# An eight-core kernel of a gated two-layer block: first straight transfers from ScalarE, another order in the sync queue, and the second batch's value products among the first scores

## The chip, the cores and the metric

The kernel runs on all 8 cores of one Trainium2 chip. Each core computes 2 of the 16 batches, and no core talks to another. The metric is the device time of the slowest core, in microseconds (us). The profile is one execution, recorded on all eight cores; the rows below are those of the slowest one, core 7, unless a group says otherwise.

## The reference

The block has four stages on x (16 x 256 rows of 512), with ctx of the same shape. The third stage, a cross attention with 16 heads of 16 channels, is the one that the change touches:

```python
x = x + tanh(g_xattn[0]) * L0_xattn(ctx, ctx, layernorm(x))      # long convolution of k*v, gated by q
x = x + tanh(g_ffn[0])   * L0_ffn(layernorm(x))                   # shared expert + top 2 of 8 experts
x = x + tanh(g_xattn[1]) * L1_xattn(layernorm(x), ctx, mask)      # 16 heads of 16 channels
x = x + tanh(g_ffn[1])   * L1_ffn(x's layernorm)                  # 4 experts by row

q = einsum('oc,bct->bot', Wq, target) + bq      # k, v the same, from ctx
dot = einsum('bhdt,bhds->bhts', q, k) / 4
dot = mask * dot - (1 - mask) * 1e6
out = einsum('bhts,bhds->bhdt', softmax(dot) * mask, v)
```

## The kernel before

**Stages.** `mix_phase` computes the convolution, `moe_phase` the experts, `attention_phase` the cross attention, `ffn_phase` the last experts. Each stage writes one instruction list per engine, and semaphores tie the lists together. The instruction orders are written out by hand. All bulk transfers of the attention are issued by the sync engine (SP), in one in-order list.

**Attention.** A unit is a pair of heads; there are 16 (`UNITS`), 8 per batch. For each pair TensorE makes every score twice. One counter n runs over 16 x 8 + 19 steps (L1393). At step n TensorE makes score product n (L1407, 128 x 512, into one of the three banks `psS`), of which VectorE takes the row maxima (L1441). From step 19 on (`BEHIND`) it also makes exponent product n - 19 (L1367, into one of three banks `psB`), which ScalarE turns into exponentials (L1307). Between the two, the eight maxima columns of a pair are turned into rows by TensorE (`turn_maxima`, L1336, at the third step of the next pair), copied by ScalarE (`maxima`, L1257, the tile `mrow`) and sent by SP into one more row of the pair's operand (`maxima_in`, L1056). The first exponent product of a pair waits for that transfer (`max_in`, L1364). After every fourth exponent product from the third pair on, eight products (L1326) multiply the exponentials with the values.

**Operands.** A pair's queries and keys lie in one of six rooms of `att_qk` (`SLOTS`), 52 rows each. They get there through DRAM: `spill` (L109) writes the split high and low parts of a 128-row projection to `att_lay` in three 256 KB transfers per (batch, side, half), and `fill` (L1047) reads a pair's 208 KB per side back. Only the queries of pair 0 take a short way: six 32 KB transfers straight from `q_hi` and `q_lo` (`straight`, L1074), issued by SP. `fill_in` counts what has landed for a room; the first score of a pair waits for it (L1402).

**Start of the attention.** The queries of the first batch are projected by TensorE (`project`, L829), biased and masked by VectorE (L933), rounded to `q_hi` by ScalarE (L750, `phi_ok`), and `q_lo` follows on VectorE (L938, `plo_ok`). The value products of batch 0 (L824) and of batch 1 (L1388, two calls of `project_values`, 12 products of 256 columns each) come before the query products of batch 1 (L1392), which wait for the last low parts from GpSimd (`zlo2_ok`, L674). Then the scores begin.

**SP's list in the loop.** For each pair e SP goes through exponent products 0, 2, 4 and 6 (L1146, by `b_ok`). At 0 it sends the maxima of pair e + 1. At 0 and 4 it fills one side of pair e + 5, and in the remaining places it issues one load of the last stage's weights (`load`, 28 in all, 256 KB each). For four of the eight head groups the softmax denominators go a way through DRAM: `denominators`, `factors`, `repeated` (a 256 KB transfer that repeats four rows over 128 partitions, L1121) and `store` (four transfers of 32 KB, L1128).

## Time and profile before

| what | value |
|---|---|
| median of 3 runs | 430.28 us (426.75 to 442.4) |
| profiled execution | 428.02 us, span of its slowest core 426.0 us |
| spans of the eight cores | 417.3 to 426.0 us |
| PE, DVE, ACT, POOL busy on core 7 | 365.6, 280.4, 180.5, 180.5 us |
| mean rate of the transfers | 141 GB/s |

The device time of the profiled execution is 2.0 us above its span. The attention covers about 245 to 371 us of the span. In the chain of work that ended last, the transfer `att_qk<-att_mrow` (the maxima) holds 5.6% of the span.

### The profile page before, as it was taken

What the parts mean: (1) busy time and instruction counts of PE and PEld (TensorE: products, weight loads), DVE (VectorE), ACT (ScalarE), POOL (GpSimd) and SP (SyncE); (2) the same over time, 40 slices, a digit from 0 to 9 for tenths busy, and PEclk for the clock granted to TensorE, in tenths of its full rate; (3) what the DMA queues carried; (4) which work ended last, traced back from release to release, by engine and by line L of the source; (5) the groups of instructions that cost most, each with busy time, mean ns of one, the idle gap of its engine ahead of it and who ended that gap; (6) DMA issues with size and microseconds to landing.
All of it is one profiled execution on the core that took longest, in us unless ns stands there. A gap on an engine that the chain in (4) does not pass through costs nothing.

```text
span 426.0 us, 5306 instructions; the slowest of 8 cores (417.3 to 426.0 us)
## 1 busy us (share of the span) xinstructions
PE 365.6 (86%) x1696; PEld 263.6 (62%) x1696; DVE 280.4 (66%) x472; ACT 180.5 (42%) x320; POOL 180.5 (42%) x161
## 2 busy tenths in 40 slices
PE   0596759586999999999999977999989997849896
PEld 0485648474788888888888834654444443247785
DVE  3689998887743637073545678687777761787672
ACT  2252401025422424240341455667766665815370
POOL 4568878944900563031220571001441772372631
PEclk9997988697899999999999988699999998979999
DMA  6999984332294475630051177155556762172231
GB/s 146 177 225 257 231 207 97 77 149 74 83 363 103 119 207 139 200 98 0 15 153 75 45 210 227 49 173 137 133 170 169 167 186 63 25 283 92 107 148 51
DMA packets 25718, 59.95 MB, mean 141 GB/s; under 512 B 4701, under 2 KB 4957, under 8 KB 24919
## 3 DMA queue, kind: packets, MB, share of 16 engines
q1 hardware_dynamic: 23819, 54.79, 45.8%
q10 hardware_dynamic: 1872, 4.82, 3.9%
q8 instruction: 14, 0.23, 0.2%
q14 instruction: 13, 0.11, 0.1%
HBM read 50.23 MB, written 9.08 MB: 139 GB/s over the span
## 4 chain that ended last, share of the span: by engine, by line
PE 59%; DMA 7%; DVE 6%; ACT 2%; issue 1%; SPq 1%; ACTq 0%; DVEq 0%
PE att_psS L1407 7%; PE att_psB L1367 7%; DMA att_qk<-att_mrow 6%; PE att_psO L1326 5%; PE moe_psD L764 4%; PE moe_psD L765 4%; PE moe_psD L766 4%; PE moe_psG L764 3%; PE moe_psU L764 3%; PE moe_psG L765 3%; PE moe_psU L766 3%; PE moe_psU L765 3%; PE moe_psG L766 3%; DVE ffn_gu_lo L1677 1%; PE att_psS L1326 1%
## 5 line engine op out<-in xcount | busy, mean ns | idle before, releaser
L1441 DVE TENSOR_REDUCE att_nmax<-att_psS 128x1 f32<-128x512 f32 x128 | 79.9, 681 | 26.9 <-PE att_psS L1407 26.9
L1307 ACT ACTIVATE att_pt<-att_psB 128x512 f32<-128x512 f32 x128 | 68.9, 596 | 36.8 <-PE att_psB L1367 27.9
L385 PE MATMUL mix_psY<-mix_kv,mix_skew 128*128 128x288 f32 (+3 forms) x256 | 51.9, 364 | 15.2 <-DMA mix_skew<-taps_pad 9.8
L1367 PE MATMUL att_psB<-att_qk 128*128 128x512 f32 x128 | 54.1, 432 | 7.9 <-DMA att_qk<-att_mrow 7.3
L1407 PE MATMUL att_psS<-att_qk 128*128 128x512 f32 x128 | 58.3, 471 | 2.8 <-DMA att_qk<-att_lay 2.1
L385 PEld LDWEIGHTS mix_psY<-mix_kv,mix_skew 128*128 128x128 f32 x256 | 45.9, 216 | 21.5 <-issue 13.4
L667 POOL TENSOR_TENSOR moe_hid<-moe_hid,cwb 128x512 f32<-128x512 f32 x12 | 19.0, 1589 | 76.9 <-DVE moe_hid L892 53.3
L1407 PEld LDWEIGHTS att_psS<-att_qk 128*128 128x128 f32 x128 | 26.1, 205 | 33.0 <-DVE att_nmax L1441 25.1
L892 DVE TENSOR_TENSOR moe_hid<-moe_psU,moe_act_g 128x512 f32<-128x512 f32 x15 | 10.4, 691 | 50.5 <-issue 29.8
L1367 PEld LDWEIGHTS att_psB<-att_qk 128*128 128x128 f32 x128 | 25.3, 200 | 21.9 <-DMA att_qk<-att_mrow 9.2
L281 POOL TENSOR_TENSOR mix_zs<-mix_z 128x352 f32<-128x352 f32 x32 | 31.5, 990 | 16.8 <-DVE mix_z L484 16.7
L723 ACT ACTIVATE moe_act_g<-moe_psG 128x512 f32<-128x512 f32 x15 | 9.0, 599 | 59.9 <-PE moe_psG L766 59.9
L1326 PE MATMUL att_psO<-att_pt,att_va 128*32 128x512 f32 x224 | 29.6, 604 | 0.7 <-ACT att_pt L1307 0.5
L1213 POOL TENSOR_TENSOR att_yo<-att_osb,mbc 128x512 f32<-128x512 f32 x4 | 5.1, 1283 | 47.4 <-ACT att_osb L1266 30.9
L1529 POOL TENSOR_TENSOR ffn_dn_lo<-ffn_dn_raw,ffn_dn_hi 128x512 fp32r<-128x512 f32 x12 | 17.3, 1460 | 13.1 <-ACT ffn_dn_hi L1560 13.1
L493 DVE TENSOR_TENSOR mix_zq<-mix_zs 128x176 f32<-128x176 f32 x32 | 19.8, 624 | 0.0
L357 ACT ACTIVATE mix_oc<-mix_o 128x256 f32<-128x256 f32 x8 | 3.3, 413 | 38.5 <-DVE mix_o L502 38.5
L765 PE MATMUL moe_psD<-moe_dn_lo,moe_h_hi 128*128 128x512 f32 x48 | 19.2, 399 | 0.0
L764 PE MATMUL moe_psD<-moe_dn_hi,moe_h_hi 128*128 128x512 f32 x48 | 18.9, 394 | 0.0
L766 PE MATMUL moe_psD<-moe_dn_hi,moe_h_lo 128*128 128x512 f32 x48 | 18.8, 392 | 0.0
L479 DVE TENSOR_TENSOR mix_z<-mix_psY,mix_qq 128x256 f32<-128x256 f32 x32 | 13.3, 415 | 8.1 <-PE mix_psY L385 6.2
L407 PE MATMUL mix_psQ<-ident,mix_xn 128*128 128x128 f32 x24 | 5.5, 378 | 13.6 <-DVE mix_xn L465 13.6
(281 smaller groups left out, 850.1 us busy)
## 6 DMA issues: line engine op xcount, KB each, us to landing
mix_skew<-taps_pad SPq DMA_DIRECT2D x32, 256.0 KB, 6.1
att_qk<-att_lay SPq DMA_DIRECT2D x31, 208.0 KB
gu_raw<-in_moe_gu SPq DMA_DIRECT2D x4, 1536.0 KB, 7.7
ffn_gu_raw<-in_ffn_gu SPq DMA_DIRECT2D x16, 256.0 KB, 3.9
ffn_gu_raw<-in_ffn_gu SPq DMA_DIRECT2D x8, 512.0 KB, 5.1
moe_dn_raw<-in_moe_dn SPq DMA_DIRECT2D x5, 768.0 KB, 5.2
cwb<-cw_rows SPq DMA_DIRECT2D x12, 256.0 KB
att_lay<-moe_k_hi SPq DMA_DIRECT2D x8, 256.0 KB, 7.3
```

Of the source, the lines that this page charges most:

```text
L281: pool.tensor_tensor(zs[:, h % RING], z[:, h % RING, :, 0:4, :], z[:, h % RING, :, 4:8, :], ALU.add).then_inc(half_ok, 1)
L385: mm = pe.matmul(psY[h % 4][:, lag * PAIRS:LB * PAIRS], skew[:, h % SKEWS, lag * P:(lag + 1) * P], kv[:, g % 2, h % QUAD, 0:LB - lag, :].r ...
L493: dve.tensor_tensor(zq[:, g % 2, i], zs[:, h % RING, :, 0:2, :], zs[:, h % RING, :, 2:4, :], ALU.add).then_inc(sum_ok, 1)
L667: pool.tensor_tensor(hid[:, j % 2, :], hid[:, j % 2, :], cwb[:, u % 2, c, :], ALU.mult).then_inc(hid2_ok, 1)
L764: pe.matmul(o, w_hi, x_hi, start=first, stop=False)
L765: pe.matmul(o, w_hi, x_lo, start=False, stop=False)
L766: return pe.matmul(o, w_lo, x_hi, start=False, stop=last)
L1307: act.activation(pt[:, e % PTS, k, j, :], psB[(8 * e + i) % 3][:], ACT.Exp).then_inc(exp_ok, 1)
L1326: mm = pe.matmul(psOut(g)[2 * HD * h:2 * HD * (h + 1), :], va[:, b, k, h0 + h, :], pt[:, (2 * g + h // 2) % PTS, k, h % 2, :], start=(k == ...
L1367: pe.matmul(psB[n % 3][:], room(e)[:, 1, j, k * P:(k + 1) * P], room(e)[:, 0, j, :], start=True, stop=True).then_inc(b_ok, 1)
L1407: pe.matmul(psS[n % 3][:], room(u)[:, 0, j, k * P:(k + 1) * P], room(u)[:, 1, j, :], start=True, stop=True).then_inc(s_ok, 1)
L1441: dve.tensor_reduce(nmax[:, u % 2, j, k:k + 1], psS[n % 3][:], AX.X, ALU.max, negate=True).then_inc(max_ok, 1)
```

## The change

Four edits. (1) ScalarE issues the four straight transfers of `q_hi`, after its instructions for the second pair of normalised rows; SP issues the two high spills of the same half ahead of the low straight transfers, and the low spill after them. (2) Ahead of the loop SP fills only pair 4; pair 5 is filled in pair 0 of the loop, and the spills of the second batch's queries (six transfers) go into pair 0, at exponent products 2 and 4. (3) In the loop both sides of pair e + 5 are filled at exponent product 0, behind the maxima, and the loads all go at product 2: two per pair, one in a pair that also repeats the factors, then 3, 2, 4 and 4 in pairs 11 to 14. (4) The second batch's value products are issued at steps 8 and 13 of the scores, into banks `psB0` and `psB1`, and ScalarE copies them out behind the first maxima.

```diff
@@ moe scalar
             part_high(2)
             part_high(3)
+            m["first_queries"](act)
             raw_values(1)
             queries_high(1)
@@ attention_phase
-            psQ, psV = (psO, psM), (psS[2], psB[0])
+            psQ, psV = (psO, psM), (psB[0], psB[1])
+        def straight(eng, head, row, part):
+            eng.dma_start(room(0)[row * HD:(row + 1) * HD, 0, head, :].bitcast(F32), part[head:P:AH // KC, 0, :].bitcast(F32)).then_inc(fill_in[0], 16)
+        def first_queries(act):
+            act.wait_ge(zeros_ok[0], 1)
+            act.wait_ge(s["phi_ok"], 1)
+            for head in range(2):
+                for row in (0, 2):
+                    straight(act, head, row, m["q_hi"])
@@ sync
             sp.wait_ge(s["phi_ok"], 1)
-            for head in range(2):
-                for row in (0, 2):
-                    straight(head, row, m["q_hi"])
+            spill(sp, lay, s, m["q_hi"], m["q_lo"], 0, 0, 0, rows=(0, 2))
             sp.wait_ge(s["plo_ok"], 1)
             for head in range(2):
-                straight(head, 1, m["q_lo"])
-            spill(sp, lay, s, m["q_hi"], m["q_lo"], 0, 0, 0)
+                straight(sp, head, 1, m["q_lo"])
+            spill(sp, lay, s, m["q_hi"], m["q_lo"], 0, 0, 0, rows=(1,))
...
             maxima_in(sp, 0)
-            for u in range(SLOTS - FIRST, SLOTS):
-                for side in (keys, queries):
-                    fill(sp, u, side)
-            for j in range(KC):
-                sp.wait_ge(qlo_ok, j + 1)
-                spill(sp, lay, s, m["q_hi"], m["q_lo"], 1, 0, j)
+            for side in (keys, queries):
+                fill(sp, SLOTS - FIRST, side)
...
             for e in range(UNITS):
+                turned = e % 2 == 0 and 3 <= e // 2 < BY_DMA + 3
                 for i in (0, 2, 4, 6):
                     sp.wait_ge(b_ok, 8 * e + i + 1)
                     if i == 0 and e + 1 < UNITS:
                         maxima_in(sp, e + 1)
-                    if i == 0 and e % 2 == 0 and 3 <= e // 2 < BY_DMA + 3:
+                    if i == 0 and turned:
                         factors(e // 2 - 3)
+                    if i == 0 and e + SLOTS - 1 < UNITS:
+                        for side in (keys, queries):
+                            fill(sp, e + SLOTS - 1, side)
+                    if e == 0 and i in (2, 4):
+                        j = i // 2 - 1
+                        sp.wait_ge(qlo_ok, j + 1)
+                        spill(sp, lay, s, m["q_hi"], m["q_lo"], 1, 0, j)
                     if i == 2 and e % 2 == 0 and 2 <= e // 2 < BY_DMA + 2:
                         denominators(e // 2 - 2)
-                    if i == 4 and e % 2 == 0 and 3 <= e // 2 < BY_DMA + 3:
+                    if i == 2 and e >= 2:
+                        fills = e + SLOTS - 1 < UNITS
+                        for _ in range(2 if fills and not turned else 1 if fills else 2 if turned else 3 if e < 13 else 4):
+                            if n == 0:
+                                for j in range(KC):
+                                    sp.wait_ge(s["lay_out"][1, 0, j], 16 * 3)
+                            if n < FE + 6 * LB:
+                                load(n)
+                                n += 1
+                    if i == 4 and turned:
                         repeated(e // 2 - 3)
                     if i == 2 and e % 2 == 1 and 4 <= e // 2 < BY_DMA + 4:
                         store(e // 2 - 4)
-                    if i in (0, 4) and 0 < e < UNITS - SLOTS + 1:
-                        fill(sp, e - 1 + SLOTS, keys if i == 0 else queries)
-                    elif e >= 2 and n < FE + 6 * LB:
-                        (the same load, one in each remaining place)
@@ scalar
-            act.wait_ge(s["rows2_out"][1], 16 * KC)
-            for r in range(2):
-                act.wait_ge(vpiece_ok, r + 1)
-                act.activation(m["x"][:, KC + r], psV[r][:], ACT.Copy).then_inc(vraw_ok, 1)
...
             maxima(0)
+            (the same four lines)
@@ tensor
-            for r in range(2):
-                project_values(pe, psV[r], m, 1, r).then_inc(vpiece_ok, 1)
...
-                if n == 2:
-                    pe.wait_ge(vraw_ok, 1)
+                if n in (8, 13):
+                    pe.wait_ge(s["projm_ok"], 1)
+                    project_values(pe, psV[n // 13], m, 1, n // 13).then_inc(vpiece_ok, 1)
```

## Rows read from the trace of the kernel before

**Rows 1.** Spans and granted clock of two of the eight cores

```profile
core 5: 422.7 us, clock 0.948
...
core 7: 426.0 us, clock 0.940
```

**Rows 2.** Who waited for maxima transfers: core 7, then core 5 (total us, times)

```profile
PEld att_psB L1367: 9.2, 4
...
PEld att_psB L1367: 6.7, 5
```

**Rows 3.** Timeline of weight loads, core 5 (265.57) and core 7: start, busy, [idle before, releaser]

```profile
265.57 0.19 PEld L1367 LDWEIGHTS att_psB<-att_qk 128*128 128x128 f32 x1 [1.11 <-DMA att_qk<-att_mrow]
...
251.79 0.30 PEld L1407 LDWEIGHTS att_psS<-att_qk 128*128 128x128 f32 x2 [2.43 <-DMA att_qk<-att_lay]
266.57 0.29 PEld L1367 LDWEIGHTS att_psB<-att_qk 128*128 128x128 f32 x1 [3.61 <-DMA att_qk<-att_mrow]
313.68 0.19 PEld L1367 LDWEIGHTS att_psB<-att_qk 128*128 128x128 f32 x1 [1.61 <-DMA att_qk<-att_mrow]
...
353.86 0.30 PEld L1367 LDWEIGHTS att_psB<-att_qk 128*128 128x128 f32 x2 [3.30 <-DMA att_qk<-att_mrow]
```

**Rows 4.** Chain that ended last: start, us, transfers from issue to landing

```profile
244.96 3.27 DMA att_lay<-gu_hi
...
248.29 3.46 DMA att_qk<-att_lay
...
261.60 4.93 DMA att_qk<-att_mrow
...
347.71 6.11 DMA att_qk<-att_mrow
```

**Rows 5.** Timeline of SP's issues, core 7, start of the attention

```profile
238.91 3.54 SPq L1074 DMA_DIRECT2D att_qk<-gu_hi  x4
...
254.00 2.99 SPq L1047 DMA_DIRECT2D att_qk<-att_lay  x4
...
260.79 0.70 SPq L109 DMA_DIRECT2D att_lay<-gu_hi  x1
```

**Rows 6.** Timeline of all engines, core 7, start of the attention

```profile
239.47 2.65 POOL L674 TENSOR_TENSOR zlo<-cwb,zhi 128x512 fp32r<-128x512 f32 x2 [1.53 <-ACT zhi L741]
...
239.97 0.28 PE L129 MATMUL att_psS<-w_hi,cr_hi 128*128 128x256 f32 x1
...
242.85 0.40 PE L118 MATMUL att_psO<-zhi,w_hi 128*128 128x512 f32 x1
...
246.04 4.87 DVE L1441 TENSOR_REDUCE att_nmax<-att_psS 128x1 f32<-128x512 f32 x8 [3.37 <-PE att_psS L1407]
...
258.58 0.63 PE L1367 MATMUL att_psB<-att_qk 128*128 128x512 f32 x1
```

**Rows 7.** Stretches of core 7: PE, PEld, DVE, ACT, POOL busy, clock, DMA share, GB/s

```profile
253.00:259.00 6.00, 6.00 (x12) 3.17 (x12) 6.00 (x12) 2.09 (x6) 4.65 (x5) 0.50 0.76 209
...
266.60:272.30 5.70, 5.70 (x14) 4.25 (x15) 3.66 (x6) 3.58 (x6) 0.00 (x0) 0.50 0.16 42
...
258.60:265.30 6.70, 4.67 (x18) 2.70 (x16) 5.91 (x10) 4.43 (x9) 0.00 (x0) 0.96 0.87 280
303.00:313.60 10.60, 9.39 (x51) 4.52 (x49) 8.24 (x14) 6.62 (x14) 3.94 (x4) 1.00 0.69 186
347.00:353.80 6.80, 4.38 (x25) 1.44 (x23) 2.23 (x4) 3.65 (x8) 6.64 (x6) 1.00 0.60 174
```

**Rows 8.** Timeline of SP's issues, core 7, in pairs 6 and 12

```profile
303.60 0.56 SPq L1121 DMA_DIRECT2D att_rec<-att_rec_rows  x1
...
346.01 0.59 SPq L1121 DMA_DIRECT2D att_rec<-att_rec_rows  x1
346.64 0.97 SPq L1135 DMA_DIRECT2D ffn_x<-rows  x2
```

**Rows 9.** Timeline of all engines, core 7: first use of the loaded rows

```profile
369.08 2.99 POOL L1521 TENSOR_TENSOR ffn_x<-ffn_x,ffn_xa 64x512 f32<-64x512 f32 x2 [14.66 <-DMA ffn_xa<-att_yo]
```

12 lines of the change are left out of this document (5 added, 7 removed).

## The prediction, on record before the result

> **What bounds the kernel now.** I read the cores first, then the chain of work that ended last, then the waits of the attention, and at last the timelines around each wait. The profiled execution took 428.0 us with a span of 426.0 us on core 7; the other cores lie between 417.3 and that, core 5 at 422.7 [rows 1], so a gain has to come on all of them. The median of the runs shown, 430.3 us, is 0.5% above this execution; the sum below is made against 428.0.
>
> In the attention TensorE is nearly always at work, and what interrupts it is one transfer: the 4 KB row of maxima. Weight loads of exponent products waited 9.2 us for it on core 7 and 6.7 us on core 5 [rows 2]. On core 7 there are four waits, at the first exponent product of pair 1 (3.61 us), of pair 8 (1.61) and of pair 14 (3.30) [rows 3], and the rest to 9.2, 0.7, at pair 12. The transfer carries almost nothing, yet takes 4.93 us before pair 1 and 6.11 before pair 14 [rows 4]. What stands ahead of it in SP's list explains that: before pair 1, four fills and six spills, 2.4 MB issued from 254.0 to 261.5 [rows 5]; before pair 14, the repeated factors and two row loads, 768 KB from 346.0 on [rows 8]. So it waits for bulk bytes. A smaller wait of the same kind is the first score product of pair 1, 2.43 us late [rows 3], because the last spill of the first half and the fill that reads it back run 3.27 and 3.46 us one after the other [rows 4].
>
> **Edit 1, straight transfers on ScalarE.** SP spends 3.54 us on issuing the four high ones, from 238.91 [rows 5]. Without them the two high spills go at once, 0.6 us each like its other issues; the two low straight transfers and the low spill follow, the latter at about 241.5 instead of 244.96. With 3.27 us to land it is there at 244.8, and pair 1's fill at 245.0 + 3.46 = 248.5, not 251.75. Step 8 needs it at about 250, so the 2.43 us wait goes, with 1.5 us to spare. ScalarE pays: its four issues take at most the 3.5 us that they took on SP, no row shows them on ScalarE. Behind them wait the copy of batch 0's second value half and the rounding of the second half of the queries. That copy is wanted at score step 1 (about 245.6), and it would end by 244.1; the rounding feeds spills that nobody awaits before pair 4. So I count nothing, 0.5 us at the upper end. The straight transfers now share the transfer engines with two spills, 512 KB or 2.4 us at 209 GB/s [rows 7]; issued by 243.4 at the latest, the time of the last one before, they land when those landed, before 245.6.
> The Trainium skill (DMA: Bandwidth & Descriptors, Issuing engines are not separate DMA queues) says that issuing from a second engine saves only the sequencer's time, since all run on the same 16 engines. By that rule the edit brings SP's 3.5 us and no earlier landing of the straight ones, which is the sum as it stands.
>
> **Edit 4, value products among the scores.** The 24 products run from 239.97 to 242.85, 0.12 us apart. Taking them away does not bring 2.9 us, since the query products behind them also need GpSimd's low parts, done at 239.47 + 2.65 = 242.12 [rows 6]. So the queries start 0.7 us earlier, and the first score product comes at 244.9 to 245.6 (now 245.6, 0.4 ahead of the first reduction at 246.04 [rows 6]); I take 245.2. Twelve products at step 8 take 1.45 us. VectorE is the pace there, 4.87 us for eight reductions [rows 6], 0.61 each, and TensorE is three banks ahead, so 1.8 us are covered; 0.25 is left for the late start. The twelve at step 13 cost the same at full clock, 1.2 us at the 0.50 of the stretch that follows now [rows 7]; I take 0.4. Their copies by ScalarE come behind the first maxima and end before the first exponential has its input.
> The product of step 8 starts now at 251.8 and the first exponent product at 258.58 [rows 3, 6], 6.8 us later. After: 245.2 + 4.9 + 0.2 = 250.3, then 6.8 and 0.4: 257.5. **Gain 1.1 us**, from 0 to 1.9.
>
> **Edit 2, spills of batch 1 behind the maxima of pair 1.** Now these maxima wait for SP to issue the six spills, and then for their bytes. After, they go as soon as the first exponent product is done, with an almost empty queue; eight steps (4.6 us) are enough. The 3.61 us go, and with them what follows: after the stall the granted clock is 0.50 and seven steps take 5.7 us [rows 7], 1.4 more than at VectorE's 0.61. But the six spills and pair 5's fills (1.95 MB) now stand ahead of the maxima of pair 2. They begin to move 2.5 us after the first exponent product; at 280 GB/s [rows 7] they are done at 9.5, and the maxima land at about 10, wanted at 9.5 to 9.8. I give back 0.5 us (0 at best, 3 at the 209 GB/s of the stretch before). **Gain 3.6 - 0.5 + 1.4 = 4.5 us on core 7**; on core 5, where that wait is 1.11 [rows 3], 0.6 and nothing for the clock.
>
> **Edit 3, fills at product 0, loads at product 2.** The bytes of a plain pair stay, 928 KB. What changes is how long before the next maxima the last of them is issued. Now a fill and a load go at products 4 and 6, right ahead of it, in pair 6 behind the 256 KB of repeated factors at 303.60 [rows 8]. After, only the factors come later than product 2. 464 KB less in the last 3 us is 2.5 us at the 186 GB/s of that stretch [rows 7]; the waits of pairs 8 and 12 are 1.6 and 0.7. Before pair 14 the factors go at 346.01 and the two row loads, 512 KB, behind them [rows 8]; after, nothing stands between factors and maxima, which at 174 GB/s [rows 7] is 2.9 us of the 3.3. Of the 5.6 us on core 7 I take 4.6 (82%), of the 5.6 on core 5 as well (0 at the low end). The last loads end one pair later; the first reader of the rows comes at 369 [rows 9], some 14 us after pair 14 begins, so that is hidden, and costs nothing up to a delay of some 8 us. The number of SP's issues stays.
>
> **Sum.** Core 7: 1.1 + 4.5 + 4.6 = 10.2, span 415.8. Core 5: 1.1 + 0.6 + 4.6 = 6.3, span 416.4. The slowest is near 416.5, and 2.0 us around it make **418.5 us**, 2.2% under 428.0.
>
> **Rivals.**
> A. *The repeated factors hold the maxima, not the order (0.20).* For it: they are the one bulk transfer that stays behind product 2, they read only four rows, and in both stretches the transfer engines are busy for only 0.69 and 0.60 of the time while transfers queue, against 0.87 before pair 1 [rows 7]. Against it: the longest wait, at pair 1, has no factors ahead, and pair 12 has them with 0.7 us. Then pairs 8, 12 and 14 keep their waits: 418.5 + 4.6 = 423.1.
> The Trainium skill (DMA: Bandwidth & Descriptors, Why a DMA increments its semaphore by 16 and not by 1) says that a transfer is split over as many engines as divide the outer sizes of both sides; four source rows would give four engines with 64 KB each. By that rule this rival is what happens, 423.1; no row here shows single engines.
> B. *The stall moves from pair 1 to pair 2 (0.15).* The same 1.5 MB of spills have to pass between two maxima. At 209 GB/s [rows 7] the maxima of pair 2 are 3 us late and the clock falls as it does now: 3 + 1.4 - 0.5 = 3.9 come back, 422.4. Against it: the last 6.7 us of these bytes moved at 280.
> C. *The clock, slower than before (0.05).* Without the values TensorE has a gap of 2.2 us ahead of the query products. Gaps of 2.4 and 3.6 us [rows 3] were followed by 0.50 [rows 7]. At half clock the 12 query products cost 2.8 us more (0.23 each), the 24 value products 2.9, and each pair 16 x 0.23 = 3.7. With start and one pair the gain of 9.5 is gone; from two on the kernel is slower, 431.6. Against it: dense work stands on both sides of the gap, and the clock was back at 0.96 when exponent products joined the scores [rows 7].
> The forecast has 0.55, its own range is 415 to 421.5; better than that 0.05.
>
> **How the numbers follow.** Two per cent, about what a measurement of this kernel can tell from no change, is 419.4 against 428.0 and 421.7 against the median. Most of the forecast's own range (0.48) lies under that, with the 0.05 better and 0.03 of A and B: faster 0.56. The rest of the forecast, of A and B, and a fifth of C are within 2%: 0.40. Slower 0.04. The range is 414 to 426: it takes in A and B; both together (427) and C are left out.
>
> **What would show it.** Right: no weight load of an exponent product waits over 1 us for the maxima, except perhaps at pair 2; the first score product of pair 1 without a wait; the first exponent product about 1 us earlier; clock 1.00 from pair 1 to 2. Wrong: waits at pairs 8 and 14 as now (A); 3 us at pair 2 (B); 0.50 in the query products (C). If the first score product comes later than 245.6, edit 1 or 4 costs where I count a gain.

## The result, and the profile after

| | kernel before | changed kernel |
|---|---|---|
| median | 428.99 us (19 runs) | 424.58 us (19 runs) |
| ratio | | 0.9913, 95% interval 0.989 to 0.9935 |
| profiled execution | 428.0 us | 423.2 us |
| spans of the eight cores | 417.3 to 426.0 us | 411.8 to 421.4 us |

The change gains 0.9%. I forecast 2.2% against the execution profiled before, and 418.5 us. In some executions the cores of one die run at a lower granted clock and the time is longer; all ratios, here and below, leave those out. The changed kernel, its fastest and its slowest core and the slowest of before (columns as in [rows 1]):

```profile
core 2: 411.8 us, clock 0.954
...
core 4: 421.4 us, clock 0.943
...
core 7: 413.0 us, clock 0.963
```

Core 7, the slowest before, is 13 us faster; core 4 takes its place, and is 1.3 us slower than it was before. So the slowest core of two profiles is no fair pair, and I take the means over eight cores beside it. All these times come from the starts in the trace of four kinds of instruction: the first query product of the first batch (L118), the exponent products (L1367 before, L1382 after) and the products that turn the result back into rows. The time of a pair runs from the weight load of its first exponent product to that of the next pair's, so a wait at the start of pair 8 is in the time of pair 7.

| stretch, us | before, mean | after, mean | before, core 7 | after, core 4 | forecast, core 7 |
|---|---|---|---|---|---|
| start to first query product | 233.9 | 233.4 | 235.7 | 236.1 | same |
| to first exponent product | 22.8 | 21.8 | 22.4 | 22.8 | -1.1 |
| pairs 0 to 6 | 44.8 | 42.5 | 47.6 | 42.3 | -4.5 |
| pairs 7 to 14 | 57.0 | 54.0 | 57.2 | 54.1 | -4.6 |
| the rest | 63.6 | 64.3 | 63.0 | 66.1 | same |
| span | 422.1 | 416.0 | 426.0 | 421.4 | -10.2 |

The profiled execution flatters the changed kernel. Over the 16 runs behind its ratio the mean span of the eight cores has a median of 417.9 us, not 416.0; the kernel before has 422.2 over 19 runs beside e1 to e4, and 422.1 in its profile. So 4.3 us of the 6.1 between the two columns of means are usual, and a second profile of the changed kernel (e13) has 417.5 us, with 55.0 in pairs 7 to 14.

Waits of core 4, then of core 7, in the changed kernel; columns: engine, tile and line that waited, releaser, total us, times, longest. They answer to [rows 2].

```profile
PEld att_psB L1382 <- DMA att_qk<-att_mrow: 4.4, 5, 1.8
...
PEld att_psB L1382 <- DMA att_qk<-att_mrow: 5.1, 5, 1.5
```

They were 9.2 us on core 7. On the mean of the eight cores these totals go from 8.2 to 4.2 us, and the cores differ more than I had allowed for: 2.0 us on core 5, 5.6 on core 3. Where it is left, the timeline of core 4's weight loads shows; it answers to [rows 3].

```profile
268.96 0.19 PEld L1382 LDWEIGHTS att_psB<-att_qk 128*128 128x128 f32 x1 [0.41 <-DMA att_qk<-att_mrow]
...
308.11 0.19 PEld L1382 LDWEIGHTS att_psB<-att_qk 128*128 128x128 f32 x1 [0.60 <-DMA att_qk<-att_mrow]
...
322.22 0.19 PEld L1382 LDWEIGHTS att_psB<-att_qk 128*128 128x128 f32 x1 [1.77 <-DMA att_qk<-att_mrow]
...
335.34 0.19 PEld L1382 LDWEIGHTS att_psB<-att_qk 128*128 128x128 f32 x1 [0.76 <-DMA att_qk<-att_mrow]
...
347.22 0.19 PEld L1382 LDWEIGHTS att_psB<-att_qk 128*128 128x128 f32 x1 [0.86 <-DMA att_qk<-att_mrow]
```

Pair 1 has no wait any more, pair 2 has 0.41 us. The other four stand at the starts of pairs 8, 10, 12 and 14, and these are the pairs whose maxima are the next thing that SP sends behind the repeated factors. The chain of core 4 has the transfers themselves, from issue to landing, as [rows 4]:

```profile
265.85 3.06 DMA att_qk<-att_mrow
...
301.94 6.13 DMA att_qk<-att_mrow
...
314.86 7.32 DMA att_qk<-att_mrow
...
329.88 5.42 DMA att_qk<-att_mrow
```

The same 4 KB row takes 3.06 us at pair 2, and 5.4 to 7.3 us behind the factors; the fourth such transfer, at 342.56, is not in the chain and takes 4.6 us. For pairs 4 to 6, with neither spills nor factors ahead, it is 2.0 us on the mean of the eight cores.

The trace also keeps an event for each share of a transfer that lands, and these events tell more than the total. A transfer of maxima lands in eight shares. Of the one issued at 301.94 four land 1.70 to 1.78 us after the issue, and the other four after 5.42 to 6.13. Over all 32 transfers of maxima that go next behind the factors (four on each core) the fourth share lands after 3.7 us in the kernel before and 1.8 us in the changed one, and the eighth, for which TensorE waits, after 6.3 and 5.6 us. The change has brought half of each row in early and the last share hardly at all. The factors' own transfer lands in four shares. (Both have one more event, about 1 us after the issue and before any of these.)

SP's issues and GpSimd's use of the factors on core 4:

```profile
299.30 0.57 SPq L1127 DMA_DIRECT2D att_rec<-att_rec_rows  x1
301.94 0.67 SPq L1071 DMA_DIRECT2D att_qk<-att_mrow  x1
...
307.99 1.29 POOL L1234 TENSOR_TENSOR att_yo<-att_yo,att_rec 128x512 f32<-128x512 f32 x1 [7.60 <-DMA att_rec<-att_rec_rows]
...
327.82 1.29 POOL L1234 TENSOR_TENSOR att_yo<-att_yo,att_rec 128x512 f32<-128x512 f32 x1
...
329.19 0.58 SPq L1127 DMA_DIRECT2D att_rec<-att_rec_rows  x1
329.88 0.68 SPq L1071 DMA_DIRECT2D att_qk<-att_mrow  x1
```

The factors go out at 299.30 and GpSimd can use them at 307.99, 8.7 us later, for 256 KB. This is one of the slow ones: the four on core 4 land after 8.6, 9.8, 5.9 and 5.1 us, and the mean over all cores is 7.1. A load carries as much, and its median is 5.2 to 5.4 us in this stretch. And in a later group SP issues the factors only at 329.19, when GpSimd's product before them (327.82, `y_ok`, for which `repeated` waits) has ended, so that factors and maxima leave together.

### The profile page after: what moved, and what is told of

Its sections match the earlier page's. It is cut to its first block, busy times and chain, and to the rows that moved or that the text cites. A ratio compares the mean times of both kernels' runs of the same rounds, so it can differ in the third digit from the quotient of the medians.

```text
span 421.4 us, 5311 instructions; the slowest of 8 cores (411.8 to 421.4 us)
## 1 busy us (share of the span) xinstructions
PE 364.4 (86%) x1696; PEld 262.6 (62%) x1696; DVE 282.6 (67%) x472; ACT 180.5 (43%) x320; POOL 180.7 (43%) x161
## 4 chain that ended last, share of the span: by engine, by line
PE 60%; DVE 7%; DMA 5%; issue 1%; ACT 1%; POOL 0%; ACTq 0%; DVEq 0%
PE att_psB L1382 6%; PE att_psS L1421 6%; DMA att_qk<-att_mrow 5%; PE att_psO L1341 5%; PE moe_psD L765 4%; PE moe_psD L766 4%; PE moe_psD L767 4%; PE moe_psG L765 3%; PE moe_psU L765 3%; PE moe_psG L766 3%; PE moe_psU L767 3%; PE moe_psG L767 3%; PE moe_psU L766 3%; DVE att_nmax L1455 2%; DVE ffn_gu_lo L1691 2%
## 5 line engine op out<-in xcount | busy, mean ns | idle before, releaser
L1455 DVE TENSOR_REDUCE att_nmax<-att_psS 128x1 f32<-128x512 f32 x128 | 79.7, 683 | 21.2 <-PE att_psS L1421 21.2
L385 PE MATMUL mix_psY<-mix_kv,mix_skew 128*128 128x288 f32 (+3 forms) x256 | 53.4, 373 | 13.3 <-DMA mix_skew<-taps_pad 8.9
L385 PEld LDWEIGHTS mix_psY<-mix_kv,mix_skew 128*128 128x128 f32 x256 | 47.2, 222 | 19.8 <-issue 9.0
L1421 PE MATMUL att_psS<-att_qk 128*128 128x512 f32 x128 | 55.7, 442 | 1.3 <-DVE att_nmax L1455 0.7
L1382 PE MATMUL att_psB<-att_qk 128*128 128x512 f32 x128 | 51.7, 411 | 3.1 <-DMA att_qk<-att_mrow 2.2
L667 POOL TENSOR_TENSOR moe_hid<-moe_hid,cwb 128x512 f32<-128x512 f32 x12 | 19.0, 1591 | 76.9 <-DVE moe_hid L893 54.2
L1421 PEld LDWEIGHTS att_psS<-att_qk 128*128 128x128 f32 x128 | 23.8, 187 | 32.7 <-DVE att_nmax L1455 27.4
L1382 PEld LDWEIGHTS att_psB<-att_qk 128*128 128x128 f32 x128 | 23.9, 188 | 15.1 <-ACT att_pt L1322 7.5
L1543 POOL TENSOR_TENSOR ffn_dn_lo<-ffn_dn_raw,ffn_dn_hi 128x512 fp32r<-128x512 f32 x12 | 18.2, 1542 | 13.7 <-ACT ffn_dn_hi L1574 13.7
L1691 DVE TENSOR_TENSOR ffn_gu_lo<-ffn_gu_raw,ffn_gu_hi 128x1024 fp32r<-128x1024 f32 x12 | 18.2, 1544 | 0.4 <-ACT ffn_gu_hi L1561 0.3
```

What stands on the lines that cost most here:

```text
L385: mm = pe.matmul(psY[h % 4][:, lag * PAIRS:LB * PAIRS], skew[:, h % SKEWS, lag * P:(lag + 1) * P], kv[:, g % 2, h % QUAD, 0:LB - lag, :].r ...
L1382: pe.matmul(psB[n % 3][:], room(e)[:, 1, j, k * P:(k + 1) * P], room(e)[:, 0, j, :], start=True, stop=True).then_inc(b_ok, 1)
L1421: pe.matmul(psS[n % 3][:], room(u)[:, 0, j, k * P:(k + 1) * P], room(u)[:, 1, j, :], start=True, stop=True).then_inc(s_ok, 1)
L1455: dve.tensor_reduce(nmax[:, u % 2, j, k:k + 1], psS[n % 3][:], AX.X, ALU.max, negate=True).then_inc(max_ok, 1)
L1691: dve.tensor_tensor(part("gu_lo", e)[:, k, :], raw("gu", e)[:, k, :], part("gu_hi", e)[:, k, :], ALU.subtract).then_inc(gulo_ok, 1)
```

## The experiments

All kernels in one table, where e9 repeats e5 and e13 the changed kernel; p7-14 is the time of pairs 7 to 14, mean and range over the eight cores of the profiled execution; "first exponent" is counted from the first query product. The stretches are means of one execution each, and the changed kernel's two profiles differ by 1.0 us in p7-14, so smaller steps in them say little.

| kernel | median, us | ratio to before | first exponent | pairs 0-6 | p7-14 |
|---|---|---|---|---|---|
| before | 428.99 | 1 | 22.8 | 44.8 | 57.0 (54.2-60.1) |
| changed | 424.58 | 0.9913 (0.989-0.9935) | 21.8 | 42.5 | 54.0 (52.7-56.5) |
| e1 without edit 1 | 424.64 | 0.9902 (0.9864-0.9941) | 22.9 | 42.9 | 55.0 (52.5-57.5) |
| e2 without edit 4 | 424.39 | 0.9894 (0.9864-0.9925) | 21.6 | 43.2 | |
| e3 without edit 3 | 426.13 | 0.9949 (0.9918-0.9979) | 22.1 | 42.6 | 57.3 (54.4-60.5) |
| e4 factors behind maxima | 428.33 | 1.0001 (0.9975-1.0027) | 22.1 | 42.6 | 57.9 (56.3-60.2) |
| e5 factors in four | 417.7, 417.9 | | 21.5 | 42.5 | 52.5 (52.5-52.5) |
| e6 a quarter of the factors | | | 21.7 | 42.7 | 52.6 (52.5-53.4) |
| e7 e4 with loads moved | 425.4, 424.1 | | 21.7 | 42.6 | 55.8 (52.7-58.2) |
| e8 half of edit 4 | | | 21.2 | | |
| e9 as e5 | 422.99 | 0.9819 (0.9768-0.987) | 22.5 | 42.7 | 52.5 (52.5-52.5) |
| e10 factors from one row | 421.5 | | 22.3 | 42.6 | 52.7 (52.5-53.6) |
| e11 before, factors in four | 425.03 | 0.9864 (0.981-0.9919) | 22.4 | 44.6 | 52.6 (52.5-53.0) |
| e12 e9 without edit 3 | 423.78 | 0.9827 (0.9755-0.9899) | 22.3 | 42.6 | 52.9 (52.5-53.7) |
| e13 changed, again | 424.78 | 0.9914 (0.9881-0.9946) | 21.8 | 42.7 | 55.0 (52.5-57.6) |
| e14 e9 and e8 | 419.64 | 0.979 (0.9748-0.9831) | 21.8 | 42.9 | 52.5 (52.5-52.5) |
| e15 e9 without edit 4 | 419.96 | 0.9797 (0.9755-0.9838) | 21.6 | 43.1 | 52.5 (52.5-52.5) |
| e16 before, edit 2, factors in four | 422.29 | 0.9841 (0.9795-0.9888) | 23.0 | 42.9 | 53.1 (52.5-56.0) |

e1 to e4 ran on one chip, e5 to e8 on a second, e9 to e12 on a third, e13 to e16 on a fourth. e5 to e8 and e10 have no ratio; e5, e7 and e10 show single times, and of e6 and e8 I use stretches of the attention alone. Nor does e2's profiled execution serve for the later pairs.

### One edit taken back at a time

**e1**, edit 1 taken back:

```diff
-            m["first_queries"](act)
...
-            spill(sp, lay, s, m["q_hi"], m["q_lo"], 0, 0, 0, rows=(0, 2))
+            for head in range(2):
+                for row in (0, 2):
+                    straight(sp, head, row, m["q_hi"])
...
-            spill(sp, lay, s, m["q_hi"], m["q_lo"], 0, 0, 0, rows=(1,))
+            spill(sp, lay, s, m["q_hi"], m["q_lo"], 0, 0, 0)
```

> The changed kernel with edit 1 undone: SP issues all six straight transfers, then the three spills. Base: the changed kernel, 424.6 us median, mean of its core spans 416.0 in the profile. My theory: edit 1 is what removes the wait at the first score of pair 1; without it that wait of about 2 us is back, partly under the value products at step 8, so the first exponent product comes 1 us later and the time is 1 us higher (425.6). The clock's drop in the query products (two cores of eight in the profile) stays, since the gap of 2.1 us there stays. Rival: edit 1 costs what it brings, since ScalarE's issues take 2.7 us: then no change within 0.5 us.

The first exponent product goes back to 22.9 us, where before has it; the total does not move by anything the interval can tell (0.9902 against 0.9913). The wait that I expected at the first score of pair 1 is only 0 to 0.8 us, 0.3 on the mean. A larger one stands where I expected none, at the very first score, which waits 0.8 to 1.2 us for the low straight transfers on six of the eight cores. Core 0 of e1, first the one and then the other:

```profile
242.26 0.53 PEld L1422 LDWEIGHTS att_psS<-att_qk 128*128 128x128 f32 x3 [1.01 <-DMA att_qk<-gu_lo]
...
248.05 0.30 PEld L1422 LDWEIGHTS att_psS<-att_qk 128*128 128x128 f32 x2 [0.39 <-DMA att_qk<-att_lay]
```

**e2**, edit 4 taken back: both value products of the second batch ahead of the query products again, in their old banks.

```diff
-            psQ, psV = (psO, psM), (psB[0], psB[1])
+            psQ, psV = (psO, psM), (psS[2], psB[0])
...
+            for r in range(2):
+                project_values(pe, psV[r], m, 1, r).then_inc(vpiece_ok, 1)
             pe.wait_ge(s["x2_ok"], T)
...
-                if n in (8, 13):
-                    pe.wait_ge(s["projm_ok"], 1)
-                    project_values(pe, psV[n // 13], m, 1, n // 13).then_inc(vpiece_ok, 1)
...
```

> The changed kernel with edit 4 undone: all 24 value products of batch 1 stand ahead of the query products again. Theory (the gap before the query products costs clock on some cores): with TensorE busy through, no core shows 0.50 in the query products, the first score comes 9.9 us after the first query product on every core (now 9.4 on most, 10.8 on two), no product at steps 8 and 13; first exponent product 0.5 us later on the cores without the drop and 1 us earlier on those with it. Time of the slowest core 0 to 1 us lower than 424.6. Rival (edit 4 is a plain gain): 1 us higher, 425.6.

The first exponent product comes at 21.6 us, not later but 0.2 us earlier than in the changed kernel, and the ratio is the same. Edit 4 brings nothing that these runs can tell. The low clock comes back with the values in front (4.5 us of it before the first exponent product on the mean, against 0.9), but it lies under VectorE's reductions and costs little there: the first exponent product comes at 21.4 to 21.5 us on the cores with some 1 us of it and at 21.6 to 21.7 on those with over 6.

**e3**, fills and loads at their old places in the loop, edits 1, 2 and 4 kept:

```diff
-                    if i == 0 and e + SLOTS - 1 < UNITS:
+                    if i == 0 and e == 0:
...
+                    if i in (0, 4) and 0 < e < UNITS - SLOTS + 1:
+                        fill(sp, e - 1 + SLOTS, keys if i == 0 else queries)
+                    elif e >= 2 and n < FE + 6 * LB:
...
+                        load(n)
```

> The changed kernel with the fills and loads of the loop from pair 1 on in their old places (one each at products 0, 2, 4 and 6); pair 0 keeps the new order. Theory (order behind product 2 matters a little, the factors matter more): the waits for maxima at pairs 7 to 15 rise from about 3.6 us a core to the old 5.6, the time by 2 us, 426.6. Rival (only start and pair 0 gave the gain): no change within 0.5 us, 424.6.

Pairs 7 to 14 take 57.3 us, as in the kernel before. So the 3 us of these pairs come from edit 3, and its size on the mean is 2.3 to 3.3 us (against 55.0 in e13 and 54.0), not 4.6. The maxima behind the factors land as in the kernel before again, the fourth share after 3.6 us and the eighth after 6.3. The ratio, 0.9949, goes the same way, though its interval overlaps that of the changed kernel.

### What holds the maxima

**e4**, the factors issued behind the maxima of the next pair instead of ahead of them:

```diff
                     if i == 0 and e + 1 < UNITS:
                         maxima_in(sp, e + 1)
+                    if i == 0 and e % 2 == 1 and 3 <= e // 2 < BY_DMA + 3:
+                        repeated(e // 2 - 3)
...
-                    if i == 4 and turned:
-                        repeated(e // 2 - 3)
```

> The changed kernel with the repeated factors (the 256 KB transfer, and SP's wait for GpSimd's earlier product ahead of it) moved from product 4 of an even pair to product 0 of the next pair, behind that pair's maxima. Theory (the factors, and SP's wait ahead of them, hold the maxima that follow): the waits at pairs 8, 10, 12 and 14 go, about 3.5 us a core, clock stays 1.00 to the last pair; 421.3 us. Rival (bulk bytes in general): the waits halve at most, 423 to 424.6. A second rival: the later factors delay the last outputs and the gain is lost in the last stage.

A miss: the time is that of the kernel before. Pairs 7 to 9 are free of waits, but pair 10 takes 9.1 us instead of 6.7, pair 12 7.7 instead of 6.7 and pair 14 9.7 instead of 8.1 on the mean (6.7 and 8.1 are e5's, without a wait). The chain and the issues of core 4 show what stood ahead of the next maxima:

```profile
318.30 7.56 DMA att_qk<-att_mrow
```

```profile
312.22 0.57 SPq L1127 DMA_DIRECT2D att_rec<-att_rec_rows  x1
312.89 0.85 SPq L1048 DMA_DIRECT2D att_qk<-att_lay  x2
313.80 0.91 SPq L1145 DMA_DIRECT2D ffn_gu_raw<-in_ffn_gu  x2
314.75 2.73 SPq L1134 DMA_DIRECT2D ffn_xa<-att_yo  x4
318.30 0.66 SPq L1071 DMA_DIRECT2D att_qk<-att_mrow  x1
```

1.3 MB in 6 us, factors and four stores among them, and the maxima took 7.56 us although the factors had gone 6 us earlier. Two readings were left: too many bytes in this pair, or factors that occupy few transfer engines for long. The landing events speak for the second: of this transfer four shares land by 1.77 us, and the other four from 6.44 us on. The next kernels were to part the two.

**e5**, the same bytes of factors in four transfers, one for each head, in the changed kernel:

```diff
-                sp.dma_start(rec[:], bass.AP(tensor=rec_rows.tensor, offset=0, ap=[[L, GH], [0, 2 * HD], [1, L]])).then_inc(rec_in, 16)
+                for h in range(GH):
+                    sp.dma_start(rec[2 * HD * h:2 * HD * (h + 1)], bass.AP(tensor=rec_rows.tensor, offset=h * L, ap=[[0, 2 * HD], [1, L]])).then_inc(rec_in, 16)
... (and the waits for rec_in count four transfers for each group)
```

> The changed kernel with the transfer of the repeated factors (256 KB to 128 partitions) split into four of 32 partitions each; the bytes are the same. Few-engines theory (a single transfer in this form runs on few of the 16 engines and holds the short transfer of the maxima behind it there): the factors land in about a third of the 7 to 9 us seen now, the waits for maxima in pairs 7 to 14 (mean 4.2 us a core) go below 2, total about 422. Bytes theory (fills, loads, factors and stores share one throughput of 180 to 220 GB/s, and the maxima come behind whatever was issued in the 5 us before them): the factors land as late as before, waits 3.5 to 5 us, and SP issues three more transfers, total 424.5 to 426.

Pairs 7 to 14 take 52.5 us, on every one of the eight cores, and the eighth share of the maxima behind the factors lands after 2.2 us instead of 5.6. The times were 417.7 and 417.9 us. The view of the tile `att_mrow` on core 4, e5:

```profile
who waited for it (us, times):
  PEld att_psB L1383: 0.9, 1
  PE att_psB L1383: 0.5, 1
```

One wait is left, at pair 2 (the chain has it as 3.23 us from 263.72). The same tile in the changed kernel has 4.4 us in five waits and 2.2 in three more. And of the tile `att_rec` on core 4, e5:

```profile
  POOL att_yo L1235: 4.1, 1
...
DMA to landing us min/median/max: 2.0/2.9/4.0
```

**e6**, only a quarter of the factors' bytes, for groups 1 to 3:

```diff
+                if g == 0:
                     sp.dma_start(rec[:], bass.AP(tensor=rec_rows.tensor, offset=0, ap=[[L, GH], [0, 2 * HD], [1, L]])).then_inc(rec_in, 16)
+                else:
+                    sp.dma_start(rec[0:2 * HD], bass.AP(tensor=rec_rows.tensor, offset=0, ap=[[0, 2 * HD], [1, L]])).then_inc(rec_in, 16)
```

> The changed kernel with the repeated factors of groups 1 to 3 cut to the first 32 partitions (64 KB instead of 256 KB; the other three heads of these groups are scaled by the factors of group 0, so this part of the output is not the reference's). If the factors' transfer holds the maxima, by its bytes or its engines: pairs 8, 10, 12 lose their waits, pairs 7 to 14 fall from 54.0 to 51.5 us on the mean, total about 422. If the loads and stores hold them: pairs 7 to 14 stay at 53.5 to 54.5, total 424 to 425. If it is mostly the wait for GpSimd's product that makes the issue late (factors and maxima issued together at 329 and 341 us on core 4): pairs 8 and 10 improve, pairs 12 and 14 do not, about 423.5.

Pairs 9 to 14 are at e5's times on all cores. Only the start of pair 8 still waits, on single cores (pair 7 takes 7.7 us instead of 6.2 on core 1): it is the one behind group 0, whose factors are the full transfer there. So it is not the loads and stores that hold the maxima, but the factors. Whether by their bytes or by their form e6 does not tell: it cuts the bytes to a quarter, and its source has an outer size of 32 instead of 4.

**e7**, e4 with the bytes level (two loads in even pairs, one in odd ones from pair 6 on):

```diff
-                        for _ in range(2 if fills and not turned else 1 if fills else 2 if turned else 3 if e < 13 else 4):
+                        for _ in range(2 if fills and turned else 1 if fills and 2 * (BY_DMA + 3) > e > 6 else 2 if fills else 3 if turned else 2 if e < 13 else 4):
```

> The factors behind the maxima in the next odd pair, as in e4, but from pair 6 on two loads in the even pairs and one in the odd ones, so that each pair carries 0.93 to 1.06 MB instead of 0.67 and 1.31. Bytes theory: e4 missed because fills, two loads, the factors and four stores of an odd pair (1.31 MB in 6.2 us) went ahead of the maxima of pair 10; with the bytes level pair 10 falls from 9.1 to below 7 us, pairs 7 to 14 from 57.9 to 54 or less, total 423 to 425. If e4's stall is a lateness in the chain of GpSimd's products and stores and not in bytes: pair 10 stays above 8.5 us and the total at 427 to 429.

Between the two: pair 10 takes 8.4 us instead of 9.1, pairs 7 to 14 take 55.8 instead of 57.9, and scatter from 52.7 to 58.2. Taking one load of 256 KB out of the 1.3 MB ahead of these maxima helps a little and does not remove the wait.

**e10**, one transfer as in the changed kernel, the same 256 KB, but all 128 partitions read one row:

```diff
-                sp.dma_start(rec[:], bass.AP(tensor=rec_rows.tensor, offset=0, ap=[[L, GH], [0, 2 * HD], [1, L]])).then_inc(rec_in, 16)
+                sp.dma_start(rec[:], bass.AP(tensor=rec_rows.tensor, offset=0, ap=[[0, P], [1, L]])).then_inc(rec_in, 16)
```

> The changed kernel with the repeated factors as one transfer of 256 KB as now, but all 128 partitions read the row of head 0 (three of four heads are scaled by the wrong factors, so the output is not the reference's): one issue, the same bytes, and the outer size of the source is 128 instead of 4. If the number of engines goes by the outer sizes of both sides: it behaves as the split into four does, factors land within 4 us, pairs 7 to 14 take 52.5 us, total 417.5 to 418.5. If cutting the transfer into four is what helped (shorter pieces between which the maxima pass): pairs 7 to 14 stay at 53.5 to 54.5, total 424 to 425.

This parts what e5 left together. Neither the number of transfers nor the bytes are changed, only the outer size of the source, from 4 to 128, and pairs 7 to 14 take 52.7 us. It also reads one row of DRAM instead of four, but so many rows e5 still read, with the same effect. Core 4 of e10, SP and GpSimd:

```profile
296.58 0.37 SPq L1127 DMA_DIRECT2D att_rec<-att_rec_rows  x1
```

```profile
301.12 1.29 POOL L1234 TENSOR_TENSOR att_yo<-att_yo,att_rec 128x512 f32<-128x512 f32 x1 [2.37 <-DMA att_rec<-att_rec_rows]
```

256 KB are usable 4.5 us after the issue, where the changed kernel needed 8.7; over all cores and groups the factors land after 4.5 us instead of 7.1. The issue itself takes SP 0.37 us instead of 0.57. A small wait is left on three cores (pair 9 takes 7.6 us instead of 6.2 on core 1). The Trainium skill (DMA: Bandwidth & Descriptors, Why a DMA increments its semaphore by 16 and not by 1) has the rule: a transfer takes the largest number of engines up to 16 that divides the outer size of both sides. By that rule the factors ran on 4 engines (source 4 rows, target 128 partitions), those of e5 and e10 on 16. The runs agree with it, and so do the landing events: the factors land in 4 shares in the kernel before and in the changed one, and in 16 in e10 and in each of e5's transfers. The events name no engine, so that the late half of the maxima comes by the four engines that carry the factors is read from the numbers alone: four shares of eight are late as long as the factors land in four, and in e10 the eighth follows the fourth by 0.5 us (2.8 and 2.3 us on the mean). An estimate that goes with it: 186 GB/s [rows 7] over 16 engines are 11.6 for one, and a quarter of 256 KB at that takes 5.6 us; spread over all of them it takes 1.4. The difference is 4.2 us. Measured it is 8.7 - 4.5 for this group on core 4, but 7.1 - 4.5 = 2.6 on the mean, so the estimate is too large.

**e9**, e5 once more, for its ratio.

> The kernel of e5 once more, for its ratio to the kernel before. Few-engines theory: total 417.5 to 418.5, ratio 0.974 to 0.976; pairs 7 to 14 take 52.5 us on all eight cores, as in e5. If e5's profile was a lucky execution: pairs 7 to 14 scatter again between 52.5 and 57 over the cores, total above 420.

0.9819, less of a gain than the two times of e5 had promised. The stretch is as in e5, 52.5 us on all eight cores, so that part was no luck. The rest was luck in part: on this chip the first stages took 236.1 us on the mean (233.3 in e5), and five cores of eight had the low clock in the query products, one in e5.

**e11**, the kernel before, with nothing but the split of e5.

> The kernel before with nothing but the factors' transfer split into four. If few engines are the whole cause of the waits of pairs 7 to 14: they fall from 57.0 to 52.5 us, while the front and pair 1 stay as before (first exponent product at 22.8, pairs 0 and 1 at 12.0), total 423 to 424.5: the split alone is worth as much as the whole change. If the order of edit 3 is needed as well: 54 to 55 us in pairs 7 to 14, total 426.

Nearly all that the waits cost in pairs 7 to 14 goes, 57.0 to 52.6 us, with the old order of fills and loads. The split alone measures 0.9864, against 0.9913 for the four edits together. The intervals overlap from 0.989 to 0.992, so that it is worth more is likely and not shown.

**e12**, e9 with edit 3 taken back as in e3.

> The changed kernel with edit 3 undone (one fill at each of the products 0 and 4, loads at 4 and 6) and the factors split into four. If edit 3 mattered only through what stood in few engines: pairs 7 to 14 take 52.5 to 53 us and the total is that of e9, 417.5 to 419. If the bytes right ahead of the maxima count by themselves: 54 us or more, total 419.5 to 421.

52.9 us in pairs 7 to 14 and the ratio of e9. With the factors in the way edit 3 was worth about 3 us of these pairs (e3), with them out of the way 0.4: without edit 3 the maxima land after 3.8 us instead of e9's 2.3, and that is still early enough. It had treated the effect: fewer bytes behind the factors meant a somewhat shorter wait.

### What is left of the front

**e8**, the first value product of the second batch back ahead of the query products, the second still at step 8:

```diff
             pe.wait_ge(s["hid_ok"], FC * MU)
+            project_values(pe, psV[0], m, 1, 0).then_inc(vpiece_ok, 1)
...
-                if n in (8, 13):
+                if n == 8:
... (its copy by ScalarE moves with it)
```

> The changed kernel with the first of the second batch's value products back ahead of the query products, where TensorE waits 2.1 us, and the second one still at step 8. If the gap drops the clock (0.50 on cores 3 and 4 in the query products, first score 10.8 us after the first of them instead of 9.4): no core has the low clock there, first score 9.4 to 9.9 us on all cores, and the spread between cores shrinks; total 423.5 to 424.5. If the fall has another cause: still 10.8 on some cores, and the total 424.5 to 425.

The rows of the low clock first, in the changed kernel, core 4 and then core 7: the two first query products behind the wait for GpSimd's low parts, and on core 4 the stretch that follows (columns as in [rows 7]).

```profile
242.57 0.77 PE L118 MATMUL att_psO<-zhi,w_hi 128*128 128x512 f32 x1 [2.11 <-POOL zlo L674]
243.13 0.63 PE L118 MATMUL att_psO<-zlo,w_hi 128*128 128x512 f32 x1
```

```profile
242.60:246.00 3.40, 3.40 (x8) 2.72 (x9) 0.69 (x1) 1.47 (x4) 2.81 (x2) 0.51 0.46 119
```

```profile
238.44 0.47 PE L118 MATMUL att_psO<-zhi,w_hi 128*128 128x512 f32 x1 [2.11 <-POOL zlo L674]
238.74 0.40 PE L118 MATMUL att_psO<-zlo,w_hi 128*128 128x512 f32 x1
...
238.50:241.30 2.80, 2.80 (x13) 2.09 (x13) 1.75 (x1) 1.80 (x4) 2.66 (x3) 1.00 0.53 151
```

The gap is 2.11 us on both. Behind it core 4 runs its products 0.43 us apart at a granted clock near 0.5 (1.2 GHz), core 7 0.23 apart at 1.00 (2.4 GHz). The first score product comes 10.9 us after the first query product on core 4 and 9.4 on core 7. Two cores of eight had this in the changed kernel, two in e13 and five in e9; none in the kernel before, where value products fill the gap. In e8 no core has it: the first score product is at 9.4 to 10.0 on all.

**e13 to e16** ran on one chip, to set the kernels beside each other.

**e13**, the changed kernel as it is.

> The changed kernel itself, on the chip of the next three. Few-engines theory, with what the earlier runs gave: ratio 0.991 to the kernel before; pairs 7 to 14 at 53.5 to 54.5 us, the turn back to rows 8 to 9 us after the last exponent product on one or two cores. If the gap drops the clock: first score product at 10.8 us after the first query product on some of the cores. Rival (chips differ and e9 only met a good one): ratio 0.98 here as well.

0.9914, the ratio of the first measurement. So the 0.979 and 0.9797 of the next two, on the same chip, are no matter of the chip.

**e14**, e9 with e8's edit.

> The factors in four, and the first of the second batch's value products ahead of the query products. Gap theory: no core has the clock at 0.50 within the query products, first score at 9.4 to 10.0 us on all, first exponent product at 20.9 to 21.8 us, ratio 0.975 to 0.980. If the fall has another cause than the gap: cores with 10.8 and 22.8 us remain, ratio 0.982 as in e9.

Half right. No core has the low clock in the query products, and the first score product is at 9.4 us on all eight. But on three cores the low clock now begins 13.1 us after the first query product, at the value product of step 8, and their first exponent product is at 23.1 us instead of 21. The fall is not removed by shortening the gap (0.70 us are left of the 2.11), it comes at another place. One core of e9, whose gap was left as it is, has it there too. Core 2 of e14 in that stretch:

```profile
246.00:251.00 5.00, 4.71 (x19) 3.73 (x19) 3.04 (x6) 2.90 (x5) 3.04 (x3) 0.66 0.59 178
```

**e15**, e9 with edit 4 taken back as in e2.

> The factors in four, edit 4 undone (both value products ahead of the query products, their copies by ScalarE ahead of its queries). Gap theory: first score at 9.9 on every core, no low clock before it, first exponent product at 21.4 to 21.8 us, less than e9's mean of 22.5 and more even over the cores; low clock later, during the first eight scores, without a price as in e2; ratio 0.977 to 0.981. If edit 4 is worth the 1 us that I forecast: first exponent product later than in e9 and e13, ratio 0.984.

The first score product is at 9.9 us and the first exponent product at 21.4 to 21.7 on every core; in e14 it scatters from 20.9 to 23.2. In time the two are alike, 419.96 and 419.64 us, both 1.1 to 1.2% under the changed kernel on the same chip. Both beat both kernels, and their ratios are the lowest of the study, though not clear of e9 and e12 (the intervals overlap). e15 is the simpler one, with one edit less than the change and the split instead.

**e16**, the kernel before with edit 2 and the split alone.

> The kernel before with the factors in four and edit 2 alone (spills of batch 1 and pair 5's fills behind the maxima of pair 1). If edit 2 carries what I forecast for it: pairs 0 and 1 fall from 12.0 to 10.3 to 10.9 us and pair 2 from 6.6 to 6.1, with the first exponent product at 22.4 to 22.9 as in e11, ratio 0.981 to 0.984 (e11: 0.986). If edits 1 and 4 made it possible (the earlier spill, the fill of pair 1): pair 0 or 1 keeps a wait of 1 to 2 us, pairs 0 and 1 at 11.5 or more, ratio as e11.

Against e11 pairs 0 to 6 fall from 44.6 to 42.9 us, most of what edit 2 has in the changed kernel. In time the step is not clear (0.9841 against 0.9864). Edit 2 needs neither edit 1 nor edit 4. Two of the eight cores still wait for maxima in the later pairs, core 1 3.3 us at pair 14, so with the old order of edit 3 the split does not always remove every wait.

## Why the prediction was wrong, step by step

**What bounds the kernel.** Right as far as it went: the 4 KB row of maxima, late by what stands ahead of it. "So it waits for bulk bytes" was the error in it. For pair 1 it holds: there 2.4 MB stood ahead, and edit 2 without edits 1, 3 and 4 removed the wait (e16 against e11). For pairs 8 to 14 it is half true: bytes made the first four shares of the maxima late (3.7 us against 1.8 without them), but the last share, which ends the wait, came after 6.3 us because of the four shares of the factors. e10 moves the same bytes at the same place and has almost no waits.

**Edit 3, the step that failed.** I priced it by bytes over the whole set of transfer engines, "464 KB less in the last 3 us is 2.5 us", and took 4.6 of 5.6 us. Measured are 3.0 us on the mean (2.0 in e13), because the one transfer that stayed behind product 2 was the one that mattered. The landing events show the step that failed: taking those bytes away brought the fourth share 1.9 us forward, near the 2.5 of the sum, and the eighth only 0.6. The waits cost these pairs 4.5 us on the mean, 57.0 against the 52.5 of e5, so my 4.6 was the price of all of them. This was rival A, to which I gave 0.20 and 423.1 us. I had its evidence in hand: transfers queued while the engines were busy for 0.60 and 0.69 of the time [rows 7], and the Trainium skill's rule, given with this rival, that named four engines. Against it I had set the wait at pair 1, which has no factors ahead of it. That counted for nothing: one wait can come from bytes and the other from few engines. A's own condition, that the waits stay as they are, held in part: they shrank to 1.5 us of the 4.5 (2.5 in e13), for the bytes behind the factors had counted too. That A's 423.1 us lies so near the 423.2 of the profiled execution is therefore luck in part: the waits cost less than A says, and the front and the end took the rest.

**Edit 2.** Right: pair 1's wait gone, 0.4 to 0.9 us at pair 2 where I had given back 0.5, the clock at 1.00 in pairs 0 to 7 on every core; rival B did not come. 4.5 us were forecast for core 7 and 0.6 for core 5; pairs 0 to 6 became 4.9 and 1.0 us shorter there, and 2.3 on the mean of eight.

**Edits 1 and 4.** The first exponent product was to come 1.1 us earlier, and came 1.0 us earlier on the mean. The parts were shared out wrongly: e1 and e2 show edit 1 to bring all of it and edit 4 nothing. The cause in edit 1 is the one forecast only in part. The first score product of pair 1 has no wait on any core, as forecast; but e1 shows that the very first score product hangs on SP's order as well, by the low straight transfers, and my sum had no term for that. In the changed kernel three cores wait 0.3 to 0.6 us there for the high ones that ScalarE issues. That the total does not show the 1 us (e1) is left open; the interval there is 0.4% wide to each side, 1.6 us.

**Rival C.** Its mechanism came, in part and for a short time: the clock fell behind the gap on two cores of eight and cost 1.5 us once, then came back. It happened on the core that set the time. With 0.05 for the case in which it makes the kernel slower it was not mispriced, but as a cost of 1.5 us it should have stood in the sum.

**The end.** I counted nothing there. On two of eight cores, core 4 among them, the products that turn the result back come 8.8 us after the last exponent product instead of 6.4. VectorE, core 4 and then core 7:

```profile
361.41 1.30 DVE L1464 TENSOR_TENSOR att_rmT<-att_recT,att_mcol 128x16 f32<-128x16 f32 x1
...
364.49 3.39 DVE L1691 TENSOR_TENSOR ffn_gu_lo<-ffn_gu_raw,ffn_gu_hi 128x1024 fp32r<-128x1024 f32 x1
```

```profile
355.56 0.17 DVE L1464 TENSOR_TENSOR att_rmT<-att_recT,att_mcol 128x16 f32<-128x16 f32 x1
...
357.46 2.18 DVE L1691 TENSOR_TENSOR ffn_gu_lo<-ffn_gu_raw,ffn_gu_hi 128x1024 fp32r<-128x1024 f32 x1
```

The same instructions take 1.30 and 3.39 us on core 4, and 0.17 and 2.18 on core 7, while GpSimd adds four row blocks (L1535, from 361.40 on core 4 and from 355.56 on core 7). With the factors in one transfer from four rows this (7.8 to 8.8 us) came on one to three cores in seven of nine profiles; in the eight profiles with the factors on an outer size of 32 or 128 (e5, e9 to e12, e14 to e16) on none of 64 cores. That the two engines hinder each other is argued from these rows only, and on both cores the multiply and GpSimd's first add start within 0.01 us of each other; no run took it away by itself, and why it went with the form of the factors is open.

**The sum.** For core 7 the forecast was 10.2 us of span; core 4 of the changed kernel stands 4.6 us below it. The 5.6 us between them, from the first table: 1.5 at the front, where the clock fell, 1.5 in pairs 7 to 14, 3.1 at the end, 0.4 ahead of the attention, and 0.8 back at pairs 0 to 6. I had worked out cores 7 and 5 and taken the slower of the two. But these stalls fall on other cores in each execution, and the time is that of the unluckiest. On the mean of all runs behind the ratios the slowest core lies 4.2 to 5.1 us above the mean of the eight in the kernel before (three chips), 4.5 and 5.3 above it in the changed kernel, and 2.2 to 2.9 in e9, e14 and e15, where the waits of pairs 7 to 14 are gone. So the change left this excess about as it was, and removing the factors' wait about halves it. With the waits really gone the sum itself would have been nearer: 418.5 was forecast, and e14 took 419.6 and e15 420.0; the 417.7 of e5 stands against 423.0 for the same kernel in e9 on another chip. I had priced the cure and not the change.

## What to carry to other kernels

When a short transfer that the main engine waits for is late, ask of each bulk transfer ahead of it not only how many bytes it has but over how many outer rows both its sides run: a broadcast of 256 KB with an outer size of 4 landed after 7.1 us here on the mean, with 128 after 4.5, and the short transfer behind it took 5.6 us instead of 2.8. A low busy share of the transfer engines does not find it by itself: on core 4, from the third transfer of factors on, it is 0.60 in the changed kernel (329.2 to 335.3 us) and 0.59 in e5 (324.4 to 330.5), where nothing waits. The landings of the short transfer show it, when a part of its shares comes early and the rest late. And where the time is that of the slowest of many cores, price what makes the cores differ, and read a stall's worth as a mean over all of them, with the spread beside it.

## What the runs showed of the hardware that I had not expected

The issue instruction itself is cheaper with the larger outer size, 0.35 us on the mean (e10) against 0.58, for the same 256 KB.

A transfer can be held in parts: of the eight shares of a 4 KB row four landed after 1.8 us and four after up to 7.3, behind a transfer that landed in four shares.

Behind the same gap of 2.11 us the granted clock fell to 0.50 on one core and stayed at 1.00 on its neighbour, 2 of 8 cores in one execution, 5 of 8 in another of nearly the same program on another chip; and with work put into the gap the fall came 13.1 us after the first query product, on 3 of 8 cores (e14).
